# A second, accumulating weight load behind every weight load of a transformer layer

**Profile.** How to read it: one execution, slowest core, us unless ns; L and a number is a source line. 1 busy time by engine, 2 the same in 40 slices (tenths; PEclk the granted TensorE clock), 3 DMA queues, 4 the chain that set the end, 5 groups by cost and what they waited for, 6 DMA issues and landing times.

```text
span 7935.7 us, 69420 instructions; the slowest of 8 cores (7878.3 to 7935.7 us)
## 1 busy us (share of the span) xinstructions
PE 6083.2 (77%) x24836; PEld 2312.8 (29%) x24836; DVE 2287.4 (29%) x3890; ACT 930.8 (12%) x1730; POOL 366.9 (5%) x368
## 2 busy tenths in 40 slices
PE   3544555788887888877885544799988889999888
PEld 1111111222222222222221111344443334444333
DVE  3332333444434343444431222111110001111000
ACT  0000000122232323222230000000000000000000
POOL 0000000000000000000000000111110001111000
PEclk7776777888888888888887777899999999999999
DMA  5345331100000001000003111788873357777443
GB/s 90 66 82 98 78 71 37 31 18 8 18 12 17 9 17 21 8 18 12 7 11 90 68 70 65 87 74 74 75 81 96 96 90 74 74 75 75 87 101 82
DMA packets 804220, 449.10 MB, mean 57 GB/s; under 512 B 539824, under 2 KB 739376, under 8 KB 803888
## 3 DMA queue, kind: packets, MB, share of 16 engines
q0 software_dynamic: 588800, 232.75, 26.2%
q10 hardware_dynamic: 157056, 109.06, 5.4%
q1 hardware_dynamic: 58032, 102.86, 3.8%
HBM read 585.06 MB, written 83.89 MB: 84 GB/s over the span
## 4 chain that ended last, share of the span: by engine, by line
PE 67%; DVE 14%; DMA 11%; issue 4%; another core or an unknown queue 1%; ACT 1%; DVEq 1%; ACTq 0%; POOL 0%; POOLq 0%; SPq 0%
PE pb L1217 11%; PE pb L1225 11%; PE pb L1280 9%; PE pb L959 5%; PE pb L920 5%; DMA w2b<-w2f_s 4%; DMA w2in<-w2t 4%; PE pb L954 4%; PE pb L1080 3%; PE pb L926 3%; PE pb L587 2%; PE pb L815 2%; PE pb L463 2%; PE pb L829 2%; DMA y1n_s<-y1n_st 2%
## 5 line engine op out<-in xcount | busy, mean ns | idle before, releaser
L1280 PE MATMUL pb<-Hbuf,w2b 128*128 128x512 bf16 x4096 | 926.4, 391 | 131.4 <-DMA w2b<-w2f_s 131.4
L1217 PE MATMUL pb<-lnf,w1s 128*128 128x512 bf16 x4096 | 931.0, 381 | 97.7 <-DMA w1s<-w1pt 97.7
L1225 PE MATMUL pb<-lnf,w3s 128*128 128x512 bf16 x4096 | 925.8, 379 | 0.0
L937 ACT ACTIVATE pt_b<-pb 128x512 bf16<-128x512 f32 (+3 forms) x1280 | 668.0, 530 | 678.5 <-PE pb L926 677.9
L1236 DVE SCALAR_TENSOR_TENSOR Hbuf<-pb,sil 128x512 bf16<-128x512 f32 x256 | 177.1, 692 | 1557.7 <-PE pb L1225 1544.6
L1280 PEld LDWEIGHTS pb<-Hbuf,w2b 128*128 128x128 bf16 x4096 | 409.0, 100 | 649.7 <-issue 192.9
L1217 PEld LDWEIGHTS pb<-lnf,w1s 128*128 128x128 bf16 x4096 | 401.9, 98 | 586.5 <-issue 106.8
L954 PE MATMUL pb<-pt_b,v_b 128*128 128x512 bf16 (+3 forms) x1280 | 486.9, 380 | 104.7 <-ACT pt_b L937 53.0
L1225 PEld LDWEIGHTS pb<-lnf,w3s 128*128 128x128 bf16 x4096 | 400.8, 98 | 483.3
L273 PE MATMUL pb<-w2in,h_b 128*128 128x512 bf16 x256 | 147.1, 588 | 465.3 <-DMA w2in<-w2t 263.9
L920 PE MATMUL pb<-qn_b,kn_b 128*128 128x512 bf16 (+3 forms) x1280 | 493.4, 385 | 0.0
(11 more groups left out here) (171 smaller groups left out, 4524.8 us busy)
## 6 DMA issues: line engine op xcount, KB each, us to landing
w1s<-w1pt POOLq DMA_DIRECT2D x128, 512.0 KB, 8.6
w3s<-w3pt POOLq DMA_DIRECT2D x128, 512.0 KB, 10.6
w2b<-w2f_s ACTq DMA_DIRECT2D x16, 4096.0 KB, 18.5
w2in<-w2t POOLq DMA_DIRECT2D x64, 512.0 KB, 6.8
w2f_s<-w2st SPq DMA_DIRECT2D x64, 512.0 KB, 2.7
xbf<-xf POOLq DMA_DIRECT2D x8, 2048.0 KB, 20.3
xog<-xof ACTq DMA_DIRECT2D x4, 4096.0 KB, 14.1
y_s<-y1st SPq DMA_DIRECT2D x64, 256.0 KB, 2.4
```

Source lines behind the costliest of these rows:

```text
L937: return s.activation(pt_b[pp][:, 0:W], sbk.ap[:, 0:W], ACT.Exp)
L1217: return t.matmul(bkG.ap[:, :], w1s[wbi][:, dc * 128:(dc + 1) * 128], lnf[:, dc * GRP + nn * 512: dc * GRP + nn * 512 + 512], start=(dc == ...
L1225: return t.matmul(bkL.ap[:, :], w3s[wbi][:, dc * 128:(dc + 1) * 128], lnf[:, dc * GRP + nn * 512: dc * GRP + nn * 512 + 512], start=(dc == ...
L1280: return t.matmul(bk.ap[:, :], w2b[wbi][:, j * DQW + mc * 128: j * DQW + (mc + 1) * 128], Hbuf[:, j * GRP + nn * 512: j * GRP + nn * 512 + ...
```

**Starting point.**

- median of 2 runs: 8202.12 us (7936.26 and 8467.98)
- profiled execution: 7937.27 us
- span of its slowest core: 7935.7 us (the others from 7878.3)
- mean granted TensorE clock: 0.865
- PE busy: 6083.2 us (77%)
- DVE busy: 2287.4 us (29%)
- GpSimd's DMA queue: 588800 packets, 232.75 MB, 26.2% of 16 engines' span

**Task.**

```python
x = L0_attn_hidden_states                  # (4, 4096, 2048), float32
x = x + attn(layernorm(x), w_qa, q_a_ln_w, w_qb, w_kva, kv_a_ln_w, w_kvb, w_o)
x = x + ffn(layernorm(x), W1, W2, W3)
...
def ffn(x, W1, W2, W3):                    # hidden width 8192
    up_gate = jnp.einsum('bsd,hd->bsh', x, W1)
    up_lin = jnp.einsum('bsd,hd->bsh', x, W3)
    hidden = jax.nn.silu(up_gate) * up_lin
    hidden = fwht(hidden)
    return jnp.einsum('bsh,dh->bsd', hidden, W2)
```

**Change tried.** Every weight, and each cosine and sine table, is split on the host into a float32 part and a float32 remainder. The remainders are further inputs of the same shapes. After each load of a weight or table, a second one, issued by GpSimd with `accum_op=ALU.add`, adds the remainder into the tile that the first one filled; it waits for the first, and the tile's readers wait for it. Since the inputs are float32, the remainders of the weights are zero.

```diff
             tw1 = G.dma(lambda g, fc=fc, wbi=wbi, w1s=w1s: g.dma_start(
                 w1s[wbi][:], w1pt.rearrange("(c p) f -> p c f", p=128)[:, :, fc * 128:(fc + 1) * 128]),
                 waits=w1s_r[wbi].take())
+            tw1 = G.dma(lambda g, fc=fc, wbi=wbi, w1s=w1s: g.dma_start(
+                w1s[wbi][:],
+                w1pt_lo.rearrange("(c p) f -> p c f", p=128)[:, :, fc * 128:(fc + 1) * 128],
+                accum_op=ALU.add), waits=[tw1])
             tw3 = G.dma(lambda g, fc=fc, wbi=wbi, w3s=w3s: g.dma_start(
                 w3s[wbi][:], w3pt.rearrange("(c p) f -> p c f", p=128)[:, :, fc * 128:(fc + 1) * 128]),
                 waits=w3s_r[wbi].take())
+            tw3 = G.dma(lambda g, fc=fc, wbi=wbi, w3s=w3s: g.dma_start(
+                w3s[wbi][:],
+                w3pt_lo.rearrange("(c p) f -> p c f", p=128)[:, :, fc * 128:(fc + 1) * 128],
+                accum_op=ALU.add), waits=[tw3])
...
             tin = G.dma(lambda g, c=c, bi=bi: g.dma_start(w2in[bi][:], w2t[c * 128:(c + 1) * 128, :]),
                         waits=w2in_r[bi].take())
+            tin = G.dma(lambda g, c=c, bi=bi: g.dma_start(
+                w2in[bi][:], w2t_lo[c * 128:(c + 1) * 128, :], accum_op=ALU.add), waits=[tin])
...
     two = G.dma(lambda g: g.dma_start(wo_b[:], woT.rearrange("(c p) q -> p c q", p=128)))
+    two = G.dma(lambda g: g.dma_start(wo_b[:], woT_lo.rearrange("(c p) q -> p c q", p=128),
+                                      accum_op=ALU.add), waits=[two])
```

More of the change, by code:

```diff
@@ L52, in host_consts @@
     fr = np.outer(np.arange(S, dtype=np.float64), inv)
-    cos = np.concatenate([np.cos(fr), np.cos(fr)], 1).T.astype(np.float32) * S4
-    sin = np.concatenate([np.sin(fr), np.sin(fr)], 1).T.astype(np.float32) * S4
+    cos64 = np.concatenate([np.cos(fr), np.cos(fr)], 1).T * np.float64(S4)
+    sin64 = np.concatenate([np.sin(fr), np.sin(fr)], 1).T * np.float64(S4)
+    cos = cos64.astype(np.float32)
+    sin = sin64.astype(np.float32)
+    cos_lo = (cos64 - cos).astype(np.float32)
+    sin_lo = (sin64 - sin).astype(np.float32)
     c["cosf"], c["sinf"] = cos.copy(), sin.copy()
+    c["cosf_lo"], c["sinf_lo"] = cos_lo.copy(), sin_lo.copy()
     c["cosfo"] = np.ascontiguousarray(cos[:, own])
     c["sinfo"] = np.ascontiguousarray(sin[:, own])
+    c["cosfo_lo"] = np.ascontiguousarray(cos_lo[:, own])
+    c["sinfo_lo"] = np.ascontiguousarray(sin_lo[:, own])
     for kd in range(8):
@@ L190, in build_nc @@
     sinfo_i = dram("sinfo", [DR, OWN], F32, I)
+    wqaT_lo = dram("wqaT_lo", [HID, QLR], F32, I)
+    wkvaT_lo = dram("wkvaT_lo", [HID, KVW], F32, I)
+    wqbT_lo = dram("wqbT_lo", [QLR, H * DQ], F32, I)
+    wkvbT_lo = dram("wkvbT_lo", [KVLR, H * (DN + DV)], F32, I)
+    woT_lo = dram("woT_lo", [HID, HID], F32, I)
+    w1pt_lo = dram("w1pt_lo", [HID, FFNH], F32, I)
+    w3pt_lo = dram("w3pt_lo", [HID, FFNH], F32, I)
+    w2t_lo = dram("w2t_lo", [FFNH, HID], F32, I)
+    cosf_lo = dram("cosf_lo", [DR, S], F32, I)
+    sinf_lo = dram("sinf_lo", [DR, S], F32, I)
+    cosfo_lo = dram("cosfo_lo", [DR, OWN], F32, I)
+    sinfo_lo = dram("sinfo_lo", [DR, OWN], F32, I)
     mask_i = [dram(f"mask{kd}", [128, 512 - 128 * (kd // 2)], F32, I) for kd in range(8)]
@@ L243, in build_nc @@
     cq_fm = sab("cq_fm", [128, QC * OWN], BF16)
+    dbg_u_sb = sab("dbg_u_sb", [128, KC * S], BF16) if cfg.get("DBG") else None
     t_kones = P.emit("v", lambda v: v.memset(kaug2[DR:DR + 1, :], 1.0), inc="vs")
@@ L425, in build_nc @@
     tw_kva = G.dma(lambda g: g.dma_start(wkva_b[:], wkvaT.rearrange("(c p) q -> p c q", p=128)))
+    tw_kva = G.dma(lambda g: g.dma_start(wkva_b[:], wkvaT_lo.rearrange("(c p) q -> p c q", p=128),
+                                         accum_op=ALU.add), waits=[tw_kva])
+    if cfg.get("DBG"):
+        dbg_wkva2 = dram("dbg_wkva2", [128, DC * KVW], BF16, N)
+        Q.dma(lambda q: q.dma_start(dbg_wkva2, wkva_b[:]), waits=[tw_kva])
     t_wsumkv = plan_wsum(wkva_b, KVW, KVW, wsumkv_b, [tw_kva])
@@ L444, in build_nc @@
                    waits=coss_r[0].take())
+        tc = G.dma(lambda g, g0=g0: g.dma_start(coss[0][:], cosf_lo[:, g0 * 512:(g0 + 1) * 512],
+                                                accum_op=ALU.add), waits=[tc])
         tsn = Q.dma(lambda q, g0=g0: q.dma_start(sins[0][:], sinf_i[:, g0 * 512:(g0 + 1) * 512]),
                     waits=sins_r[0].take())
+        tsn = G.dma(lambda g, g0=g0: g.dma_start(sins[0][:], sinf_lo[:, g0 * 512:(g0 + 1) * 512],
+                                                 accum_op=ALU.add), waits=[tsn])
         if g0 == 0:
@@ L477, in build_nc, with dcp @@
                 bk.free.append(tev)
+                if cfg.get("DBG"):
+                    def dcp(v, mc=mc, g0=g0):
+                        sl = slice(mc * S + g0 * 512, mc * S + (g0 + 1) * 512)
+                        return v.tensor_copy(dbg_u_sb[:, sl], ckv_fm[:, sl])
+                    P.emit("v", dcp, waits=[tev], inc="vs")
                 def sq(v, mc=mc, g0=g0):
@@ L541, in build_nc @@
     barrier()
+    if cfg.get("DBG"):
+        dbg_xbf = dram("dbg_xbf", [128, DC * 512], BF16, N)
+        dbg_wkva = dram("dbg_wkva", [128, DC * KVW], BF16, N)
+        Q.dma(lambda q: q.dma_start(dbg_xbf, xbf[(S // 512 - 1) % 2][:]))
+        Q.dma(lambda q: q.dma_start(dbg_wkva, wkva_b[:]))
+        barrier()
     stA1.close()
@@ L559, in build_nc @@
     tw_qa = G.dma(lambda g: g.dma_start(wqa_b[:], wqaT.rearrange("(c p) q -> p c q", p=128)))
+    tw_qa = G.dma(lambda g: g.dma_start(wqa_b[:], wqaT_lo.rearrange("(c p) q -> p c q", p=128),
+                                        accum_op=ALU.add), waits=[tw_qa])
     t_wsumq = plan_wsum(wqa_b, QLR, QLR, wsumq_b, [tw_qa])
@@ L634, in build_nc @@
     barrier()
+    if cfg.get("DBG"):
+        dbg_ckv = dram("dbg_ckv", [128, KC * S], BF16, N)
+        dbg_kaug = dram("dbg_kaug", [DR + 1, S], BF16, N)
+        dbg_cq = dram("dbg_cq", [128, QC * OWN], BF16, N)
+        dbg_u = dram("dbg_u", [128, KC * S], BF16, N)
+        Q.dma(lambda q: q.dma_start(dbg_ckv, ckv_fm[:]))
+        Q.dma(lambda q: q.dma_start(dbg_kaug, kaug2[:]))
+        Q.dma(lambda q: q.dma_start(dbg_cq, cq_fm[:]))
+        Q.dma(lambda q: q.dma_start(dbg_u, dbg_u_sb[:]))
     stA2.close()
@@ L700, in build_nc @@
             waits=wqb_r[pbi].take())
+        twq = G.dma(lambda g, hp=hp, pbi=pbi: g.dma_start(
+            wqb_b[pbi][:],
+            wqbT_lo.rearrange("(c p) q -> p c q", p=128)[:, :, hp * 2 * DQ:(hp + 1) * 2 * DQ],
+            accum_op=ALU.add), waits=[twq])
         twk = G.dma(lambda g, hp=hp, pbi=pbi: g.dma_start(
@@ L704, in build_nc @@
             waits=wkvb_r[pbi].take())
+        twk = G.dma(lambda g, hp=hp, pbi=pbi: g.dma_start(
+            wkvb_b[pbi][:],
+            wkvbT_lo.rearrange("(c p) q -> p c q", p=128)[:, :, hp * KVWID:(hp + 1) * KVWID],
+            accum_op=ALU.add), waits=[twk])
         for hl in range(2):
@@ L808, in emit_prep @@
                     coso[cbi][:], cosfo_i[:, og * 512:(og + 1) * 512]), waits=coso_r[cbi].take())
+                tc = G.dma(lambda g, og=og, cbi=cbi: g.dma_start(
+                    coso[cbi][:], cosfo_lo[:, og * 512:(og + 1) * 512],
+                    accum_op=ALU.add), waits=[tc])
                 tsn = Q.dma(lambda q, og=og, cbi=cbi: q.dma_start(
                     sino[cbi][:], sinfo_i[:, og * 512:(og + 1) * 512]), waits=sino_r[cbi].take())
+                tsn = G.dma(lambda g, og=og, cbi=cbi: g.dma_start(
+                    sino[cbi][:], sinfo_lo[:, og * 512:(og + 1) * 512],
+                    accum_op=ALU.add), waits=[tsn])
                 bk = bank[0]
@@ L1357, in _prep_inputs @@
         "w3pt": w["w3pt"], "w2t": w["w2t"], "gq": w["gq"], "gkv": w["gkv"],
+        "wqaT_lo": w["wqaT_lo"], "wkvaT_lo": w["wkvaT_lo"], "wqbT_lo": w["wqbT_lo"],
+        "wkvbT_lo": w["wkvbT_lo"], "woT_lo": w["woT_lo"], "w1pt_lo": w["w1pt_lo"],
+        "w3pt_lo": w["w3pt_lo"], "w2t_lo": w["w2t_lo"],
         "h128": c["h128"], "m64": c["m64"], "r64t": c["r64t"], "idenf": c["idenf"],
         "cosf": c["cosf"], "sinf": c["sinf"], "cosfo": c["cosfo"], "sinfo": c["sinfo"],
+        "cosf_lo": c["cosf_lo"], "sinf_lo": c["sinf_lo"],
+        "cosfo_lo": c["cosfo_lo"], "sinfo_lo": c["sinfo_lo"],
     }
@@ L1363, in _prep_inputs, with _hilo @@
     return d, own
+def _hilo(a):
+    a64 = np.asarray(a, np.float64)
+    hi = a64.astype(np.float32)
+    lo = (a64 - hi).astype(np.float32)
+    return hi, lo
 def _shared_weights(cfg, L0_attn_w_qa, L0_attn_q_a_ln_w, L0_attn_w_qb, L0_attn_w_kva,
@@ L1371, in _shared_weights @@
     perm = w1_perm(FFNH)
[L1372 to L1383, removed]
+    w = {}
+    for name, val, tf in (
+        ("wqaT", L0_attn_w_qa, lambda a: a.T),
+        ("wkvaT", L0_attn_w_kva, lambda a: a.T),
+        ("wqbT", L0_attn_w_qb, lambda a: a.T),
+        ("wkvbT", L0_attn_w_kvb, lambda a: a.T),
+        ("woT", L0_attn_w_o, lambda a: a.T),
+        ("w1pt", L0_ffn_W1, lambda a: a.T[:, perm]),
```

(10 more changed lines are left out.)

**Outcome.** Run time went up by 31.2%.

The kernel became slower: 1.312 times the time before (95% interval 1.305 to 1.319). The median of the 11 executions is 10,429 us; the profiled one took 10,393.9 us, and its slowest core spans 10,392.4 us, 2,456.7 us more than the profiled one before.

The account below looks back on a forecast made before the run. The prediction took DMA transfers in the gate/up loop, outgrowing what TensorE's work can hide, to bound the kernel. Its terms summed as 7,937 + 2,400 + 640 + 260 = 11,240 us; it predicted 11,200 us, range 9,600 to 13,300.

Parts of the forecast that it names:

- the transfers bound the step, and two buffers can't hide that: Gate/up loop: the DMA engines need 18.8 us a step more than TensorE; two buffers can't hide a throughput limit.
- an accumulating load costs twice a plain one, so that a step takes 11 + 22 = 33 us: Gate/up loop: plain loads hold the DMA engines 11 us a step, accumulating ones, estimated at twice that, 22 us more.
- the waits of the second loads for the first: GpSimd's ordered queue: each second load must wait for its first to land, so a step needs at least two dependent transfers.
- loads priced alike and no wait: Gate/up loop: if an accumulating load costs no more than a plain one, steps take about 22 us, the kernel some 9,500.
- The loop's term: Gate/up loop of the feed-forward part: 18.8 us a step more than TensorE needs, over 128 steps, +2,400 us.
- the fold of W2 loses 640 us: Fold of W2: the second load takes 13.6 us, some 10 us of it exposed, over 64 slabs, adding 640 us.
- the loads that open the stages 260 us: Loads of wo, wqa and wkva at the start of their stages: twice 131 us, adding 260 us.
- the head-pair weights and the cosine tables stay hidden under attention: Attention: the loads of head-pair weights and cosine tables should stay hidden; no time was added for them.
- the other side: Gate/up loop: accumulating transfers mostly overlap in 23% idle DMA time, steps stay within 14.24 us, about 7,980 us; within 2%: 0.02.

**Why the prediction was right, and what was mis-sized in it.**

**The main cause.** Predicted were 11,200 us, in a range of 9,600 to 13,300; measured were 10,429 us in the median, and 10,392 us in the profile against 7,936 us before. The gate/up loop of the feed-forward part turned from a loop that TensorE paces (14.2 us a step) into one that its weight loads pace (29.2 us a step). The 128 steps lost 128 x 15.0 = 1,920 us of the 2,457 us. With the second loads of W1 and W3 taken out alone, the step went back to 14.25 us and cores 0 to 3 took at most 8,414 us instead of 10,392 us.

**What the 15.0 us a step consist of.** Each part was changed by itself:

| gate/up loop | step, us | over 14.2 us |
|---|---|---|
| as changed: the second load waits for the first, and adds | 29.2 | 15.0 |
| waits, does not add | 26.1 | 11.9 |
| adds, the two first loads issued ahead of the two second ones | 25.0 (26.2 on cores 0 to 3) | 10.8 (12.0) |
| does not add, waits for no first load | 23.2 | 9.0 |
| waits and adds, 128 long rows in place of 2,048 short ones | 23.3 | 9.1 |
| waits and adds, but only 128 of the 2,048 rows | 17.9 | 3.7 |

The largest part is plain transfer: four loads of 2,048 rows instead of two, about four of them always in flight, nothing added and no first load waited for, took 23.2 us, 9.0 us more than TensorE needs. Giving up the adding with the waits kept saved 3.1 us, and giving up the waits as well another 2.9 us. These two shares hold for that order of taking away: with the pauses taken out first, by issuing both first loads ahead, a step with adding took 25.0 us, which leaves 1.8 us for the adding and the remaining waits together (3.0 us by the 26.2 us of cores 0 to 3); on cores 6 and 7 it took 23.0 to 23.3 us, no more than without adding. Short rows are a good part of the transfer's price: second loads of the same bytes in 128 rows instead of 2,048 saved 5.9 us. The Trainium skill ("DMA: Bandwidth & Descriptors", section "Why small descriptors are slow (HBM only)") states a fixed overhead per packet and per descriptor, which makes small ones slow; the run with long rows agrees in its direction. Whether the DMA engines themselves or the memory behind them set the 23.2 us is not shown.

**That the transfers bound the step, and two buffers can't hide that: right.** The traces show it: TensorE's waits for W1 and W3 rose from 97.7 us to 1,682 us, over all 128 steps, and the largest of the three parts is throughput.

**That an accumulating load costs twice a plain one, so that a step takes 11 + 22 = 33 us: the term that was mis-sized.** No accumulating load took twice a plain one (medians from issue to landing): 7.6 against 8.7 us for a slab of W2, 64.1 against 68.2 us for wo, 50.0 against 41.2 us for wqa, and in the loop, at the same place in the queue, 9.9 to 11.7 us against 8.2 to 9.4 us. In the loop the adding was worth at most 3.1 us for the two loads of a step, where the estimate put 11 us on it. The prediction named the waits of the second loads for the first, but put no time on them; they cost about as much as the adding. That the estimate came near the measured step (33 against 29.2 us) was in part luck, as these two errors partly cancel: with loads priced alike and no wait, the predicted step was 22 us, and the run without adding and without waits for first loads took 23.2 us. The loop's term was 2,400 us; the two feed-forward parts lost 978 + 987 = 1,965 us. The Trainium skill ("Collectives: The Full Stack", section "The bandwidth ceiling: the fold count and why AG ≠ RS ≠ AR") says that in a ring collective a reduce-scatter runs at about half the rate of an all-gather, because its add needs two source reads. No run here is a ring; the accumulating loads show no such factor.

**That the fold of W2 loses 640 us and the loads that open the stages 260 us: the right places, too large.** Both were priced at twice a plain load. TensorE's wait for the slabs of W2 rose by 336 us (from 263.9 to 599.5 us), 5.2 us for each of 64 slabs where 10 us were taken. Its waits for the first use of wkva, wqa and wo rose by 24, 49 and 69 us, 142 us in all, so by about one plain load each and not two.

**That the head-pair weights and the cosine tables stay hidden under attention: right, but for the first pair.** Attention lost 21 us, of which 19 us are the wait for the first head pair's weights (from 34.9 to 54.0 us).

**That the accumulating transfers overlap in the idle DMA time, so that nothing changes (the other side): it fell.** Its mistake is to read the DMA share as room. Before, windows over the loop read 0.77 to 0.88 on the eight cores. With about four loads in flight and none waiting for a first load, they read 1.06 to 1.17, so 1.00 is not the ceiling of this share, and the step was then 22.1 to 25.3 us long.

**What to carry to other kernels.**

When a loop's transfers already fill three quarters of the compute time, expect a second pass over the same bytes to make the transfers the pace, whatever it does with them: here no variant that moved all the bytes, adding or not, in short rows or long, came below 22 us a step. Price it as loads, and then add what the waits between dependent loads cost. In a queue that issues in order, a load that waits for its predecessor also holds everything behind it: issuing the independent loads first took 3.0 us (cores 0 to 3) to 4.2 us (all cores) off a step of 29.2 us. If a remainder is known to be zero on the host, as for float32 weights here, loading it buys nothing, and it cost nearly all of the 2,457 us.

**What the runs showed that was not expected.**

- An accumulating load from float32 in HBM into bf16 on chip is far from twice the plain casting load: 7.6 us for 512 KB in long rows, against 8.7 us for the plain first load there and 6.8 us for the same load in the kernel before. In the loop the adding cost about 1.5 us a load while the loads went in pairs, and less with more of them in flight.
- A dependent second load that moved 32 KB made a step 3.7 us longer; the wait needs no bytes to cost.
- The share of the DMA engines can read above 1 (1.08 and 1.11 in two runs), so 0.77 didn't mean that 23% were left.
- With the first loads of W1 and W3 issued ahead of the second ones, adding included, cores 6 and 7 took 23.0 to 23.3 us a step (clock 0.76) and cores 0 and 1 25.4 to 26.7 us (clock 0.81 to 0.82), at the same work. The cause is open: that the cores share the memory is a guess, and no run here tells why.
